# Layer 3's expert routing carried out inside the latent attention instead of in a stage of its own

## The diff under test

The router's matrix is appended to the matrix of the values, so that the projection writes 32 logits beside the 64 value columns of each token, and VectorE copies them to `prob`. In the softmax stage VectorE carries out one step of the routing in each of slots 1 to 24, between the reduction of one half of the row maxima and what it did after it; ScalarE takes the exponential at the end of slot 4. In slots 35 and 36 TensorE turns the weights, four blocks each, into the banks that held the row maxima, ScalarE copies them out, and they are stored. The routing stage is gone. The experts' weights load within the experts stage, in three parts: the shared expert, pairs 1 to 3, pairs 4 to 16; TensorE waits for each part at the first unit that reads it.

```diff
@@ -468,7 +468,8 @@
         loads = [(wqT[:, :, :], dram["wqT"]), (wo[:, :, :], dram["wo"]), (up[:, :, :], dram["up"]),
-                 (down[:, :, :].rearrange("p j c -> p (j c)"), dram["w_down"])]
+                 (down[:, :, :].rearrange("p j c -> p (j c)"), dram["w_down"]),
+                 (w_sb[:, heads * lat + P + kvh * lat:], router)]
...
@@ -505,11 +506,12 @@
             dve.wait_ge(loaded, 16 * len(loads))
             keys = w_sb[:, heads * lat:heads * lat + P].rearrange("p (r c) -> p r c", c=kvh * lat)
             nc.vector.tensor_copy(keys, down[:, 0, :].unsqueeze(1).broadcast_to([P, P // (kvh * lat), kvh * lat]))
-            nc.vector.tensor_copy(w_sb[:, heads * lat + P:], down[:, 1, :]).then_inc(spread, 1)
+            nc.vector.tensor_copy(w_sb[:, heads * lat + P:heads * lat + P + kvh * lat], down[:, 1, :])\
+                .then_inc(spread, 1)
             dve.wait_ge(spread, 1)
...
@@ -549,10 +551,12 @@
             for i in range(BLOCKS):
                 dve.wait_ge(s_prod, i + 1)
                 nc.vector.tensor_copy(kT[:, i * COLS:(i + 1) * COLS], turned[i % 2][groups][:, :])
-                nc.vector.tensor_copy(v[:, i * TPB:(i + 1) * TPB, :], rows[i % 2][:, :, :]).then_inc(s_kv, 1)
+                nc.vector.tensor_copy(v[:, i * TPB:(i + 1) * TPB, :], rows[i % 2][:, :, 0:2 * lat])
+                nc.vector.tensor_copy(logits[:, i * TPB:(i + 1) * TPB, :], rows[i % 2][:, :, 2 * lat:])\
+                    .then_inc(s_kv, 1)
...
+        experts, top_k = prob.shape[2], route["top_k"]
+        bias = sb(f"{name}_bias", [P, experts])
+        fixed, mask, equal, keep = (sb(f"{name}_{w}", [P, TILES, experts]) for w in ("fixed", "mask", "equal", "keep"))
+        most = sb(f"{name}_most", [P, TILES, 8])
+        col = [sb(f"{name}_col{k}", [P, TILES]) for k in range(2)]
+        combT = [sb(f"{name}_combT{k}", [experts, COLS]) for k in range(4)]
+        R = {w: sem(f"{name}_r_{w}") for w in ("bias", "chain", "shifted", "exp", "keep", "turned", "copied")}
+        stored = [sem(f"{name}_r_stored{k}") for k in range(4)]
+        WEIGHTS_AT = GROUPS + SCORE_LAG
         block = ctx.enter_context(nc.Block())
+
+        @block.sync
+        def _(sp):
+            sp.dma_start(bias[:, :], route["bias"]).then_inc(R["bias"], 16)
+            for i in range(BLOCKS):
+                sp.wait_ge(R["copied"], i + 1)
+                sp.dma_start(route["rows"][:, i * COLS:(i + 1) * COLS], combT[i % 4][:, :]).then_inc(stored[i % 4], 16)
+            for k in range(4):
+                sp.wait_ge(stored[k], 32)
...
+            def turn_weights(i):
+                if i == 0:
+                    pe.wait_ge(R["keep"], 1)
+                    pe.wait_ge(S["topout"], 2 * GROUPS)
+                    pe.wait_ge(S["ntopT"], BATCH)
+                if i >= 4:
+                    pe.wait_ge(R["copied"], i - 3)
+                for t in range(TPB):
+                    ins = nc.tensor.transpose(top_ps[0:experts, i % 4, t * P:(t + 1) * P], keep[:, i * TPB + t, :],
+                                              on.ident[:, :])
+                ins.then_inc(R["turned"], 1)
+
             for n in range(SLOTS):
                 scores_and_tops(n - SCORE_LAG, 0, n - 1, 1)
                 if batch_at(n, TURN_AT) is not None:
@@ -763,6 +797,9 @@
                     token_major(batch_at(n, TOKMAJ_AT), 0)
                 if batch_at(n, TURN_AT) is not None:
                     turn_output(batch_at(n, TURN_AT))
+                if n in (WEIGHTS_AT, WEIGHTS_AT + 1):
+                    for i in range(4):
+                        turn_weights(4 * (n - WEIGHTS_AT) + i)
...
+            def exp_logits():
+                act.wait_ge(R["shifted"], 1)
+                nc.scalar.activation(prob[:, :, :], prob[:, :, :], ACT.Exp).then_inc(R["exp"], 1)
+
+            def copy_weights(i):
+                act.wait_ge(R["turned"], i + 1)
+                if i >= 4:
+                    act.wait_ge(stored[i % 4], 16)
+                nc.scalar.activation(combT[i % 4][:, :], top_ps[0:experts, i % 4, :], ACT.Copy).then_inc(R["copied"], 1)
 
             for n in range(SLOTS):
                 if is_group(n, SCORE_LAG):
@@ -802,6 +849,11 @@
                     exps(*group_at(n, SCORE_LAG), 1)
                 if batch_at(n, TURN_AT) is not None:
                     copy_output(batch_at(n, TURN_AT))
+                if n == 4:
+                    exp_logits()
+                if n in (WEIGHTS_AT, WEIGHTS_AT + 1):
+                    for i in range(4):
+                        copy_weights(4 * (n - WEIGHTS_AT) + i)
...
+            done = [0]
+
+            def link(ins):
+
+                done[0] += 1
+                ins.then_inc(R["chain"], 1)
+                dve.wait_ge(R["chain"], done[0])
+
+            def wide(a):
+                return a.unsqueeze(2).broadcast_to([P, TILES, experts])
+
+            def each(out, a, b, op):
+                link(nc.vector.tensor_tensor(out[:, :, :], a[:, :, :], b, op))
+
+            def route_step(n):
+
+                last = wide(most[:, :, top_k - 1])
+                if n == 1:
+                    link(nc.vector.tensor_reduce(col[0][:, :], prob[:, :, :], AX.X, ALU.max))
+                elif n == 2:
+                    nc.vector.tensor_tensor(prob[:, :, :], prob[:, :, :], wide(col[0][:, :]), ALU.subtract)\
+                        .then_inc(R["shifted"], 1)
+                    dve.wait_ge(R["shifted"], 1)
+                elif n == 6:
+                    dve.wait_ge(R["exp"], 1)
+                    link(nc.vector.tensor_reduce(col[0][:, :], prob[:, :, :], AX.X, ALU.add))
+                elif n == 7:
+                    link(nc.vector.reciprocal(col[1][:, :], col[0][:, :]))
+                    each(prob, prob, wide(col[1][:, :]), ALU.mult)
+                elif n == 8:
+                    dve.wait_ge(R["bias"], 16)
+                    each(fixed, prob, bias[:, :].unsqueeze(1).broadcast_to([P, TILES, experts]), ALU.add)
+                elif 9 <= n < 13:
+                    for t in range(8 * (n - 9), 8 * (n - 8)):
+                        ins = nc.vector.max(most[:, t, :], fixed[:, t, :])
+                    link(ins)
+                elif n == 13:
+                    each(keep, fixed, last, ALU.is_gt)
+                elif n == 14:
+                    each(equal, fixed, last, ALU.is_equal)
+                elif n == 15:
+                    link(nc.vector.tensor_reduce(col[0][:, :], keep[:, :, :], AX.X, ALU.add))
+                    link(nc.vector.tensor_scalar(col[0][:, :], col[0][:, :], -1.0, float(top_k), ALU.mult, ALU.add))
+                elif n == 16:
+                    link(nc.vector.memset(fixed[:, :, :], 1.0))
+                    link(nc.vector.memset(fixed[:, :, 0:1], 0.0))
+                elif n == 17:
+                    link(nc.vector.tensor_tensor_scan(mask[:, :, :].rearrange("p t e -> p (t e)"),
+                                                      fixed[:, :, :].rearrange("p t e -> p (t e)"),
+                                                      equal[:, :, :].rearrange("p t e -> p (t e)"), 0.0, ALU.mult,
+                                                      ALU.add))
+                elif n == 18:
+                    each(mask, mask, wide(col[0][:, :]), ALU.is_le)
+                elif n == 19:
+                    each(equal, equal, mask[:, :, :], ALU.mult)
+                elif n == 20:
+                    each(keep, keep, equal[:, :, :], ALU.add)
+                elif n == 21:
+                    each(keep, keep, prob[:, :, :], ALU.mult)
+                elif n == 22:
+                    link(nc.vector.tensor_reduce(col[0][:, :], keep[:, :, :], AX.X, ALU.add))
+                elif n == 23:
+                    link(nc.vector.tensor_scalar(col[0][:, :], col[0][:, :], 1e-12, None, ALU.max))
+                    link(nc.vector.reciprocal(col[1][:, :], col[0][:, :]))
+                elif n == 24:
+                    nc.vector.tensor_tensor(keep[:, :, :], keep[:, :, :], wide(col[1][:, :]), ALU.mult)\
+                        .then_inc(R["keep"], 1)
+                    dve.wait_ge(R["keep"], 1)
+
             for n in range(SLOTS):
                 if is_group(n, 1):
                     reduce_tops(*group_at(n, 1), 1)
+                route_step(n)
                 if batch_at(n, TURN_TOPS_AT) is not None:
                     negate_tops(batch_at(n, TURN_TOPS_AT))
...
-def top_route_stage(nc, on, name, dram, experts, top_k, rows, weights):
...
-def summed_experts_stage(nc, on, name, experts, w_sb, rows, route):
+def summed_experts_stage(nc, on, name, experts, w_sb, rows, route, late):
...
+        arrived = {q: sem(f"{name}_arrived{q}") for q in (late if late is not None else ())}
...
             def load(n, k):
                 i, q = place_of(n)
+                if i == 0 and q in arrived:
+                    for dst, src in late[q]:
+                        sp.dma_start(dst, src).then_inc(arrived[q], 16)
                 if q == 0:
```

(63 more changed lines are left out.)

## The program it belongs to

```python
xn = _layernorm(x, axis=-1)
s = _L2_attn_ref(xn, ...)            # 8 heads, latent keys and values of 2 x 32, causal over 256 tokens
g = _silu(_L2_ffn_ref(xn, ...))
x = x + s * g

def _L2_ffn_ref(hidden_states, router_weight, e_score_bias, ...):   # E = 32, TOP_K = 6
    x = hidden_states.reshape(-1, h)
    shared_out = jax.nn.silu(x @ shared_gate_w.T) * (x @ shared_up_w.T) @ shared_down_w.T
    router_logits = x @ router_weight.T
    routing_weights = jax.nn.softmax(router_logits, axis=-1)
    corrected = routing_weights + e_score_bias
    _, top_idx = jax.lax.top_k(corrected, TOP_K)
    top_w = jnp.take_along_axis(routing_weights, top_idx, axis=-1)
    top_w = top_w / jnp.clip(top_w.sum(axis=-1, keepdims=True), 1e-12)
    combine = jnp.zeros((T, E)).at[jnp.arange(T)[:, None], top_idx].add(top_w)
    ...                              # hmid: silu(gate) * up of every expert
    y = jnp.einsum('tei,ehi->teh', hmid, down_proj)
    return jnp.einsum('teh,te->th', y, combine) + shared_out
```

## The kernel as it stood

| stretch of the span (us) | what runs | TensorE busy | VectorE busy | ScalarE busy | TensorE clock granted |
|---|---|---|---|---|---|
| 1044 to 1079 | projection of the latent attention | 31.24 | 9.46 | 10.22 | 0.89 |
| 1268 to 1293 | last slots of its softmax stage | 19.55 | 4.86 | 7.27 | 1.00 |
| 1293 to 1310 | routing: logits, expert weights loading | 13.87 | 1.09 | 0.00 | 0.53 |
| 1310 to 1337 | routing: softmax and choice | 0.12 | 24.85 | 1.06 | 0.50 |
| 1337 to 1345 | routing: turning and storing | 6.22 | 0.00 | 4.69 | 0.71 |
| 1346.4 to 1352 | first units of the experts | 5.58 | 0.69 | 1.95 | 0.51 |
| 1352 to 1450 | experts | 98.00 | 51.89 | 26.79 | 1.00 |

### Its profile

One profiled execution on the slowest core, in us unless ns is written; L12 is line 12 of the kernel. 1 busy time (PEld: TensorE's weight loads), 2 busy tenths in 40 slices (PEclk: granted clock), 3 DMA queues, 4 the chain that ended last, 5 costly groups with the idle time before them and its releaser, 6 DMA issues. The chain is left out here.

```text
span 2451.6 us, 43851 instructions
## 1 busy us (share of the span) xinstructions
PE 1862.2 (76%) x17678; PEld 1330.3 (54%) x17678; DVE 1347.5 (55%) x2633; ACT 737.3 (30%) x1176; POOL 470.1 (19%) x525
## 2 busy tenths in 40 slices
PE   5498851699998686189994999999378886477994
PEld 2366530577766475157763666666266665254552
DVE  5455369666654101535544555555698886892433
ACT  1544221155551133124441232232233332002221
POOL 0122020133331533300000000000000000246883
PEclk9699876599995598579995999999688888688997
DMA  1000000000003353100002333332100000105554
GB/s 41 3 3 3 10 4 0 3 2 3 2 2 92 119 159 107 43 1 2 3 2 65 99 94 95 90 94 80 36 1 1 1 1 1 47 0 144 114 115 100
DMA packets 100213, 109.33 MB, mean 45 GB/s; under 512 B 19896, under 2 KB 67648, under 8 KB 99904
## 3 DMA queue, kind: packets, MB, share of 16 engines
q1 hardware_dynamic: 82880, 81.00, 11.4%
q0 software_dynamic: 17152, 25.75, 5.1%
HBM read 84.94 MB, written 21.77 MB: 44 GB/s over the span
## 5 line engine op out<-in xcount | busy, mean ns | idle before, releaser
L2526 DVE TENSOR_TENSOR f2e_prod<-f2e_upp,f2e_silu 128x512 f32<-128x512 f32 x136 | 94.0, 691 | 172.1 <-PE f2e_upp L2461 159.5
L2471 PEld LDWEIGHTS f2e_downp<-f_down,f2e_h 128*128 128x128 f32 x1088 | 142.6, 192 | 64.8 <-issue 61.8
L1509 DVE TENSOR_REDUCE a_tops<-a_top 128x6 f32<-128x768 f32 x128 | 122.6, 958 | 91.8 <-PE a_top L1342 91.8
L2499 ACT ACTIVATE f2e_silu<-f2e_gatep 128x512 f32<-128x512 f32 x136 | 81.2, 597 | 255.1 <-PE f2e_gatep L2457 255.0
L2457 PE MATMUL f2e_gatep<-xnT_sb,f_gate 128*128 128x512 f32 x272 | 141.8, 604 | 3.1 <-PEq L69 3.1
L2471 PE MATMUL f2e_downp<-f_down,f2e_h 128*128 128x128 f32 x1088 | 143.4, 275 | 0.5 <-DVE f2e_h L2537 0.5
L2461 PE MATMUL f2e_upp<-xnT_sb,f_up 128*128 128x512 f32 x272 | 140.0, 596 | 0.0
L1418 ACT ACTIVATE a_probs<-a_score 128x768 f32<-128x768 f32 x128 | 103.7, 810 | 110.8 <-PE a_score L1332 110.8
L1627 POOL MEMSET a_attn<- 128x1024 f32 x2 | 1.8, 952 | 649.9 <-POOLq L69 649.9
L1476 POOL TENSOR_SCALAR_AFFINE_SELECT a_probs<-a_probs 128x512 f32<-128x512 f32 x128 | 81.2, 634 | 215.3 <-ACT a_probs L1418 215.3
L829 DVE TENSOR_REDUCE a2a_tops<-a2a_top 128x6 f32<-128x768 f32 x64 | 61.4, 959 | 90.4 <-PE a2a_top L704 65.7
(11 more groups left out here) (503 smaller groups left out, 4810.7 us busy)
## 6 DMA issues: line engine op xcount, KB each, us to landing
f2e_weight<-f_rows SPq DMA_DIRECT2D x256, 128.0 KB, 3.0
f3e_w_gate<-in_f_gate SPq DMA_DIRECT2D x16, 256.0 KB
f3e_w_up<-in_f_up SPq DMA_DIRECT2D x16, 256.0 KB
f3e_w_down<-in_f_down SPq DMA_DIRECT2D x16, 256.0 KB
f1e_x<-f_sorted_x SPq DMA_DIRECT2D x24, 128.0 KB, 2.4
f_sorted_y<-f1e_y SPq DMA_DIRECT2D x24, 128.0 KB, 1.8
f_w<-in_f_w SPq DMA_DIRECT2D x1, 2048.0 KB, 7.9
f_sorted_x<-xn_sb SPq DMA_DIRECT2D x1, 2048.0 KB
```

The costliest lines, as they stand in the source:

```text
L1509: nc.vector.tensor_reduce(tops[:, :, lo:lo + 2].rearrange("p a c -> p c a"), banks.rearrange("p c (a k) -> p c a k", k=P), AX.X, ALU.max)\
L2471: ins = nc.tensor.matmul(down_ps[i % 2][:, t, :], h[n % 3][:, t * P:(t + 1) * P], w_sb["down"][:, q, :], start=(q == 0 and t == 0), stop=( ...
L2499: nc.scalar.activation(silu[n % 3][:, :], gate_ps[n % 2][:, :], ACT.Silu).then_inc(S["silu"], 1)
L2526: nc.vector.tensor_tensor(prod[n % 2][:, :], up_ps[n % 2][:, :], silu[n % 3][:, :], ALU.mult)\
```

## Expected

It took the routing stage as a serial gap of 53.7 us, with TensorE the limit in the attention; 53.7 - 4 - 2 - 3 - 4 - 2 + 2 = about 40 us saved turns 2446.4 into 2407 us, range 2398 to 2420 us.

## Measured

Change in run time: -1.5%.

The changed kernel took 2403.52 us (median of 4 runs, 2392.21 to 2412.1) against 2445.47 us before (4 runs); the ratio is 0.9847, 95% interval 0.981 to 0.9884. By the medians the change saves 42.0 us in the first comparison and 29.8 us in the second, by the ratios 1.5 and 1.4%.

The account below looks back on a forecast made before the run.

Parts of the forecast that it names:

- The sum of 40 us: Whole kernel: 53.7 - 4 - 2 - 3 - 4 - 2 + 2 = about 40 us saved.
- a stage that ran alone is gone: Between the attention's last store and the experts' first matmul: the change removes the serial gap of 53.7 us.
- The step of the attention's slack: Attention slots: maxima are ready 1.8 us before TensorE turns them, so a VectorE step of 1.22 us fits.
- the scan and the pairs of operations: Attention slots: the 2.29 us scan and paired operations may push a slot by some tenths; 2 us for all.
- 1 us on the exponential: Attention: the exponential between ScalarE's own operations costs 1 us.
- The first wait of the experts: Start of the experts: a stage switch with the shared expert's weights to be waited for, about 4 us.
- the load within the experts stage: Experts: 3 MB at 290 GB/s need over 10 us, four units about the same; a wait of perhaps 2 us.
- a wait at the fourth pair: Experts, fourth pair: a wait for the weights of perhaps 2 us.
- a first stretch at full clock: Experts' first units, 5.6 us at clock 0.51 before: may run at full clock, giving back 2 us.
- Turning the weights in the last slots: Last attention slots: eight copies of 0.586 us are 4.7 us, part in idle time, so a cost of 4 us.
- The wider product in the projection: Projection: the wider value matmuls take about 2 us.
- The rival: Attention: VectorE's steps delay TensorE, half clock for half of it costs some 90 us; about 2485 us, chance of slower 0.03.

Follow-up runs that it names:

- second comparison: The changed kernel, unchanged, measured again beside the kernel before: 2414.2 us against 2443.98 us, ratio 0.9864.
- second pair of traces: Both kernels, unchanged, traced once more: the kernel before took 2449.97 us in one run, the changed kernel 2414.2 us (4 runs).

## Afterwards

### Why the prediction was right, and where it was not

The forecast was 2407 us with a range of 2398 to 2420 us; the kernel took 2403.5 us, and 2414.2 us in a second comparison. The direction and the main mechanism were right. The sum of 40 us was too large: the stretches that the change touches give 34.2 and 32.4 us in two pairs of traces. The terms as written add up to 40.7 us (the 2407 us stand for 39.4 us). Against them the experts stage came out 10.2 us worse, the attention 2.4 us and the projection 1.5 us better, and the gap as forecast within 0.2 us. That the first median lies below the forecast all the same is luck as far as the traces show: the code ahead of layer 3, the same in all kernels, took anywhere from 1019.4 to 1037.6 us in eight traces, and the changed kernel's first trace was the quickest of them.

**The main cause of the outcome: a stage that ran alone is gone.** Between the attention's last store and the experts' first matmul 53.7 us passed, and now 4.2 us. In the 53.7 us VectorE was busy 25.9 us and TensorE 20.2 us, one after the other. Moving only the logits into the projection shortened the gap by 16.9 us for 0.8 us in the projection, and that kernel took 2430.3 us (2448.6 us before beside it); the rest comes from VectorE's and ScalarE's work moving into the attention. From the projection to the end of the experts the kernel took 666.5 us before, 650.5 us with the logits alone moved and 632.3 us with the whole change. There 23.7 us of VectorE's work cost 3 us: without those steps the attention took 218.0 us, with them 221.7, and 0.6 us of the difference is there before the first step.

**The step of the attention's slack: right in its mechanism, in its size by luck.** The prediction said that TensorE sets the pace there and takes the negated maxima 1.8 us after they are ready, so that a step of 1.22 us fits, and put 2 us on the scan and the pairs of operations and 1 us on the exponential; 3.0 us were measured in all. The places were others than it thought. The scan of slot 17 cost 0.4 us and all behind it 0.1 us, and the exponential shows no cost of its own; 1.13 us come from the step in slot 2, where no scores yet run between the maxima and their turning, 1.2 us where the clock of the attention rises, 34 us after its first copy instead of 30 to 31 us, and 0.3 us right behind that. What makes the clock rise later is not shown, only that the loss and the late rise go together in this kernel: with the same steps and the weights loaded early the clock rose after 31 us, the 1.2 us were absent, and the steps cost 1.7 us. A second operation of 1.2 us in each of the 24 slots cost 13.2 us, so the slack that the prediction counted on is real, and one step uses most of it: in one slot the maxima were ready 0.67 us before their use, where it had been 1.8 us.

**The first wait of the experts: right.** 4 us were put on the stage switch with the shared expert's weights; 4.2 and 4.4 us were measured in two traces.

**The step that failed: the load within the experts stage.** The prediction put 2 us on a wait at the fourth pair, since 3 MB at 290 GB/s take as long as four units, and gave 2 us back for a first stretch at full clock: nothing net. The experts stage grew from 363.7 to 373.9 us, and in the second pair of traces from 361.0 to 373.2 us. The rate of 290 GB/s was right for the large loads, but they did not start with the stage. They were issued only from 7.6 us after its first load on, behind six reads of weight rows, during which the queue moved 24 to 168 GB/s, and landed after 22.6 us. TensorE waited 0.75 us at the second unit and 5.5 us at the fifth. And the clock was not kept: granted 0.50 (1.2 GHz) for 9.7 us after the first wait of 4.7 us, and 0.50 again for 3.6 us after the wait of 5.5 us. With the weights loaded during the attention instead, the gap was 1.0 us, the clock 1.00 from the first matmul on, and the experts took 361.0 us; the whole kernel took 2397.1 us. So the late load costs 12 to 13 us of the experts stage and 3 us of the gap.

How much of this comes from the order in the queue alone is not shown, since no run moved only the row reads. An estimate: all 3.3 MB at 290 GB/s take 11.5 us, so without the row reads between them they would have landed at about 1292 us, while TensorE was ready for its fifth unit at 1297.9 us, and at full clock (2.6 us a unit) would have been at about 1294 us. The forecast of a small wait there would then have held, at the price of later row reads.

The Trainium skill, "DMA: Bandwidth & Descriptors", section "Queues, rings and completion order", says that each DMA engine consumes the descriptors of a queue in ring order. The trace agrees: of the loads on the one queue the six row reads, issued first, landed by 1293.9 us and the first large load at 1296.6 us. Landing is not in strict order, though: a row read issued at 1295.8 us landed at 1302.8 us, ahead of the last large load, issued at 1292.2 and landed at 1303.4 us. The Trainium skill, "TensorE: Matmul & The Clock Gate", section "HAM oscillation — how this bites in real kernels", describes waits for DMA between bursts of matmuls after which each burst starts at the lower clock. The traces agree: waits of 4.7 and 5.5 us in one trace of the changed kernel, of 4.8 and 6.6 us in the other, were each followed by matmuls at half clock.

**Two terms that were too large.** Turning the weights in the last slots was put at 4 us and cost 1.6 us, since most of the eight copies fell into ScalarE's idle time. The wider product in the projection was put at 2 us and cost 0.5 us; in the six traces that have it the projection took 31.6 to 32.8 us, against 32.0 us in both traces without it, so its cost hardly stands out of the scatter.

**The rival.** The prediction's way to a slower kernel was TensorE held up in most slots and granted half clock for half of the attention, with 2485 us. It did not come about: the attention's main stretch had a clock of 0.92 after 0.93. Even with a second operation in each slot, which did hold TensorE up in 20 places, the attention grew only by the 13 us.

### What to carry to other kernels

Work that holds one engine while the others stand still can go into a stage that another engine limits, at a small share of its length, as long as each piece is shorter than the time between that engine's product and its use; read this time in the timeline of one slot, not from busy shares. A removed stage may have hidden something else, here a load of 3 MB: give that a new place to hide in before the join, or look at the order in which the queue will issue it. When two single profiles are compared, cut them at points that both kernels have; of the 51.5 us between these two, 18 were scatter of two stages that the change does not touch.

### What the runs showed of the hardware that was not expected

After the same 3.14 us without a matmul, TensorE went on at half clock in one trace of the kernel before (2.04 us for the first gate product) and at full clock in the other (1.10 us); its experts stage took 363.7 us in the one and 361.0 us in the other, and the 5.6 us at half clock account for about that. With the logits moved alone the first product after a pause of 3.13 us took 1.10 us too, and the clock fell to half only behind it. A pause of 1.4 us did not lower the clock in the one trace that had it; pauses of 4.7 us and more at the start and at the fifth unit of the experts did in all eight cases, in four traces (both of the changed kernel, the one without routing steps, the one with a second operation in each slot).

The same matmuls at the end of layer 2's attention, in code that no kernel changes, took 37.0 us at a mean clock of 0.94 in one trace and 45.8 to 46.6 us at 0.63 to 0.65 in seven. The centroid experts' stage with the normalisation behind it took between 264.4 and 273.1 us in the eight traces, at mean clocks of 0.71 to 0.73.
